# VectorE's multiplication by the inverse deviation, moved from the head of a step to the end of the step before

**Trace summary.** One profiled execution on the slowest core, in us unless ns is written; L12 is line 12 of the kernel. 1 busy time (PEld: TensorE's weight loads), 2 busy tenths in 40 slices (PEclk: granted clock), 3 DMA queues, 4 the chain that ended last, 5 costly groups with the idle time before them and its releaser, 6 DMA issues. The chain is left out here.

```text
span 2368.0 us, 47172 instructions
## 1 busy us (share of the span) xinstructions
PE 2090.8 (88%) x16800; PEld 1083.3 (46%) x16800; DVE 1666.4 (70%) x1943; ACT 1474.5 (62%) x3182; POOL 990.1 (42%) x861
## 2 busy tenths in 40 slices
PE   4799999999999764999999999867999999999996
PEld 2455555555555331333333433224555555555553
DVE  3778788888888365666666666137788888888883
ACT  4577777777767421365566566535677677677673
POOL 0576666666676020000000000006666666666660
PEclk8899999999999886799999999869999999999997
DMA  3011111111111013011011010000111111111111
GB/s 98 21 24 23 27 22 39 32 33 23 27 22 23 32 48 103 20 40 37 27 42 37 28 40 22 1 29 21 24 27 22 22 43 28 33 27 22 22 26 40
DMA packets 55879, 75.48 MB, mean 32 GB/s; under 512 B 8904, under 2 KB 28188, under 8 KB 55744
## 3 DMA queue, kind: packets, MB, share of 16 engines
q1 hardware_dynamic: 55744, 73.68, 11.9%
HBM read 30.79 MB, written 8.39 MB: 17 GB/s over the span
## 5 line engine op out<-in xcount | busy, mean ns | idle before, releaser
L1194 DVE TENSOR_REDUCE nm<-psr 128x1 f32<-128x640 f32 (+6 forms) x352 | 353.9, 1028 | 168.8 <-PE psr L837 167.2
L1524 POOL TENSOR_TENSOR t<-qkn,rope_n 128x512 f32<-128x512 f32 x256 | 395.2, 1565 | 83.0 <-DVE qkn L1010 83.0
L1511 POOL TENSOR_TENSOR pr<-pr,psum_e 128x512 f32<-128x512 f32 x256 | 261.5, 1043 | 368.0 <-DVE psum_e L988 367.7
L1365 ACT ACTIVATE pr<-ps,nmax 128x128 f32<-128x128 f32 x1024 | 278.6, 387 | 10.6 <-DVE nmax L1038 10.1
L646 PE MATMUL ps<-wqkv_s,hs 128*128 128x512 f32 x512 | 248.2, 608 | 26.4 <-DVE hs L969 9.1
L1353 ACT ACTIVATE prT<-psr 128x512 f32<-128x512 f32 x256 | 140.0, 597 | 194.4 <-PE psr L691 193.4
L1438 ACT ACTIVATE y_in<-ps 128x512 f32<-128x512 f32 x320 | 182.7, 597 | 123.3 <-PE ps L860 101.2
L1530 POOL TENSOR_TENSOR t<-t 128x512 f32<-128x512 f32 x128 | 221.6, 1731 | 86.6 <-DVE t L1020 78.5
L1438 ACT ACTIVATE t<-ps 128x512 f32<-128x512 f32 (+2 forms) x304 | 152.9, 530 | 136.0 <-PE ps L860 103.5
L1548 POOL COPY gel<-y_att 128x256 f32<-128x256 f32 x16 | 6.4, 402 | 529.6 <-PE ps L873 529.5
L1038 DVE TENSOR_REDUCE nmax<-ps 128x8 f32<-128x1024 f32 x128 | 155.9, 1218 | 71.8 <-PE ps L677 71.7
(11 more groups left out here) (152 smaller groups left out, 4247.5 us busy)
## 6 DMA issues: line engine op xcount, KB each, us to landing
vprev<-vown SPq DMA_DIRECT2D x260, 128.0 KB, 2.3
prT<-scratch SPq DMA_DIRECT2D x24, 144.0 KB
pr<-scratch SPq DMA_DIRECT2D x72, 48.0 KB
wqkv_s<-wqkv SPq DMA_DIRECT2D x4, 768.0 KB, 4.7
scratch<-qT SPq DMA_DIRECT2D x24, 128.0 KB, 2.4
scratch<-oT SPq DMA_DIRECT2D x24, 128.0 KB, 2.3
qkn<-scratch SPq DMA_DIRECT2D x20, 144.0 KB
vown<-scratch SPq DMA_DIRECT2D x60, 48.0 KB
```

The source lines that it names most:

```text
L1194: dve.tensor_reduce(nm[:, g % 2, heads[0]:heads[0] + len(heads), t], where[:, :, 0:(t + 1) * P] if 2 <= t < 4 else flat, axis=AX, op=ALU.m ...
L1365: last = act.activation(pr[:, u, j, :], ps_s[:, j // 4, (j % 4) * P:(j % 4 + 1) * P], ACT.Exp, bias=nmax[:, u, j:j + 1])
L1511: pool.tensor_tensor(half, half, psum_e[:, b % 2, 1, 4 * h:4 * h + 4].unsqueeze(2).broadcast_to([P, 4, P]), ALU.mult).then_inc(p_norm.sem, 1)
L1524: pool.tensor_tensor(dst, src, tab, ALU.mult).then_inc(t2_done.sem, 1)
```

**Timings so far.**

| | us |
|---|---|
| time, median of 3 (2370.28 to 2372.46) | 2370.67 |
| the profiled execution's own time | 2370.19 |
| its span in the profile | 2368.0 |
| TensorE matmul busy | 2090.8 (88%) |
| VectorE busy | 1666.4 (70%) |
| ScalarE busy | 1474.5 (62%) |
| GpSimd busy | 990.1 (42%) |

**Task.**

```python
def _layer(x, wqkv, qs, ksc, wo, lg, lb, w1, b1, w2, b2):
    ...
    k = l2norm(k) * ksc
    q, k = rotary_xpos(q, k)
    o = local_attention(q, k, v)
    o = o.transpose(0, 2, 1, 3).reshape(b, n, INNER)
    x = x + o @ wo
    h = shift_token(x)
    mu = h.mean(-1, keepdims=True)
    var = h.var(-1, keepdims=True)
    h = (h - mu) / jnp.sqrt(var + 1e-05) * lg + lb
    h = h @ w1 + b1
    a, g = jnp.split(h, 2, axis=-1)
    h = a * jax.nn.gelu(g, approximate=False)
    x = x + h @ w2 + b2
    return x
```

**Change tried.** The multiplication of the centred tokens by the inverse deviation leaves `layer_norm` (first slot, tile n-2) and becomes `scale_centred`, in the last slot of the step before, after the cosine products and ahead of the sum of q. The instruction and the two semaphores that it waits for are the same.

```diff
+                def scale_centred():
+
+                    if tile1 is None:
+                        return
+                    need(dve, rstd_done, *tile1, 1)
+                    need(dve, hc_done, *tile1, 1)
+                    dve.tensor_tensor(hc[:], hc[:], rstd[:], ALU.mult).then_inc(hn_done.sem, 1)
+
                 def layer_norm():
 
                     if tile2 is None:
                         return
-                    need(dve, rstd_done, *tile2, 1)
-                    need(dve, hc_done, *tile2, 1)
-                    dve.tensor_tensor(hc[:], hc[:], rstd[:], ALU.mult).then_inc(hn_done.sem, 1)
                     need(dve, hn_done, *tile2, 1)
                     need(dve, a_ps, *tile2, 0)
                     dve.wait_ge(w2_in, 48 * (tile2[0] + 1))
@@ -1136,6 +1141,8 @@
                         gated(2)
                     if s == 2:
                         layer_out()
+                    if s == 3:
+                        scale_centred()
                     if tile0 is not None:
                         rope_sum(s)
```

**Effect.** Change in run time: -0.33%.

The changed kernel takes 2363.34 us (median of 7 runs, 2360.69 to 2367.00); the kernel before took 2371.82 us beside it (7 runs, 2370.00 to 2372.66). The ratio is 0.9967, 95% interval 0.9955 to 0.9978: 0.33% or 8.5 us faster. The profiled execution's span is 2362.3 us, 5.7 us under the one before. TensorE's matmuls are busy for 2090.5 us (before 2090.8), VectorE for 1675.7 (1666.4), ScalarE for 1473.0 (1474.5) and GpSimd for 984.6 (990.1). VectorE is busier by 9 us in a kernel that is shorter: part of that time it stands still inside an instruction.

The account below looks back on a forecast made before the run. TensorE was taken as nearly full, held up once a step by the norm. Net 0.13 - 0.27 = -0.14 us a step, over 32 tiles -4.5 us; with part of the wait staying, 2368 us, range 2358 to 2377.

Parts of the forecast that it names:

- the main mechanism: At the end of each step, VectorE and GpSimd take turns at operands in memory; the second instruction stands still.
- The gap is mostly not won: VectorE's 1.16 us wait: multiplication finishes near 323.35, then the sum of q stands still, ending near 325.1.
- What VectorE saves: Ahead of hn on VectorE: the 0.21 us wait goes, and perhaps some of hn's 0.74 us.
- what TensorE's later wait is worth: TensorE's wait for GpSimd's normalised probabilities, 0.27 us, set against a gate 0.13 later: net -0.14 us a step.
- TensorE's late transposes bind in every step: Rival on TensorE's transposes: 32 x 0.13 = 4 us slower, more where hn had not waited, some 2377 us.
- VectorE keeps its turn for both instructions: Rival for the multiplication and sum of q on VectorE: hn over 1 us earlier, about 2358 us.

**Why the prediction was right, and where it was wrong.**

The forecast was 2368 us with a range of 2358 to 2377; measured were 2363.34. The time lies in the range and the main mechanism held, but "faster by over 0.2%", which came true, had been given a chance of 0.34, less than the 0.41 for "within 0.2%". The gain of 8.5 us was three times the forecast 2.7 us, because one term was mis-sized and another, with the opposite sign, was not foreseen. That the two partly cancel is luck: with the unforeseen loss at the end of each block taken out, the kernel took 2355.56 us, below the range.

**Main cause.** Two VectorE instructions of the same form (two operands in memory, 128 x 512: the multiplication and the sum that closes the rotation of q) take turns with GpSimd's sum of k (the same for k), and the one that comes second stands still behind it and takes 1.76 us instead of 0.69. The change only swaps which one that is. The swapped order brings VectorE's next step forward by 0.59 us (from 5.62 to 5.03 us after the last cosine product), and the time from one centring of the tokens to the next got shorter by 0.60 us where hn (the normed tokens times the norm's scale, the gate's input) lies in the program's loop, and by 0.2 where that step is unrolled: 13.7 us over both blocks. With the multiplication at the same late place but behind the sum of q the kernel took 2370.47 us, the time of before: the later place alone gained nothing, the gain goes with the order.

**"The gap is mostly not won": right.** I argued that the multiplication would stand in VectorE's wait of 1.16 us until GpSimd's sine product is done, that GpSimd's sum of k would then take its turn, and that the sum of q would stand still in place of the multiplication. The trace shows the multiplication at 1.16 us and the sum of q at 1.76. With the sum of k held back by a semaphore the sum of q took 0.68, and the kernel 2350.5 us. The Trainium skill, in "SBUF — State Buffer", section "Who interferes with whom", has a VectorE instruction with two inputs in SBUF contend with a GpSimd instruction that reads SBUF, and calls this contention an exclusive lock; the trace agrees, with the 1.77 and 1.76 us of whichever came second.

**What VectorE saves: half foreseen.** The 0.59 us have three parts. The wait for the multiplication's own semaphore ahead of hn, 0.21 us before, is gone, since the sum of q now stands between the two; with the overlap of consecutive starts that makes 0.29 (from the end of the pair to the start of hn: 0.21 before, -0.08 after). hn itself takes 0.62 in place of 0.74, which makes 0.13 up to the next start. And the pair ends 0.17 earlier, which I had not foreseen: an instruction that is released by GpSimd's end needs 0.72 us more (322.70 to 323.42), one that already stands waiting for its turn only 0.54 (321.49 to 322.03). The Trainium skill, in "VectorE: DVE Perf Modes", section "The TRN2 errata", gives (N+151)/0.96 ns for an fp32 `tensor_tensor` add. For 512 elements that is 691 ns, and 533 without the fixed part; the 0.69 us of an undisturbed sum of q agree, and the 0.54 us lie near the 533: an estimate by that page is that a waiting instruction has its fixed part behind it, which no run here tests. No run here took these three parts one by one.

**The step that failed: what TensorE's later wait is worth.** I had TensorE's gate start 0.13 us later, set against that a later wait for GpSimd's normalised probabilities at its idle time of 0.27 us, and called the net 0.14 us a step; measured were 0.60, and 0.2 in unrolled steps. The gate started 0.20 us earlier: the sum of q ended 0.17 us earlier than reckoned, and the gate started 0.93 us after the transposes of q and k, not 1.09. And the wait was worth more than its idle time. TensorE turns the probabilities after VectorE has made the reciprocal of their sum and GpSimd has multiplied by it, and this chain moved with VectorE: the reciprocal and GpSimd's multiplication started 0.59 us earlier, the third gate matmul behind the turned probabilities 0.58, and the step was 0.60 shorter. From the gate's start to its third matmul it took 4.97 us before, 4.59 after the change, and 4.21 in the kernel with the sum of k held back, where TensorE did not wait for the probabilities at all: that wait had held it up by as much as 0.76 us.

Two comparisons show that the gate's start did not set the step. In the unrolled steps the gate started 7.70 us after the centring before and 7.84 after the change, yet the reciprocal came at 9.57 in place of 9.78, the third gate matmul at 12.42 in place of 12.63, and the step was 0.2 us shorter. And with the sum of k held back the gate started 0.15 us later than in the changed kernel while the step lost another 0.43 us. So TensorE, busy for 43.04 of 45.00 us, still waited each step for a chain that begins at VectorE, which by its busy time had 8.8 us to spare.

**What was not foreseen: the drains.** I multiplied by 32 tiles as if each step were full. In the last rotating step of each block there are no projections to cover TensorE's wait for the later sum of q. There it stood idle for 1.81 us, its granted clock fell from 1.00 to 0.50, and the drain (the end of a block, where no next tile enters) took 2.3 us more, with about 1 us more behind it: 6.8 us in both blocks, half of what the full steps saved. With the order of before in those two steps alone the kernel took 2355.56 us, 7.8 under the changed kernel. How much of that is the late sum of q and how much the clock was not separated there. An estimate comes from the kernel with the sum of k held back, where the sum of q is early in both drains: the drain whose clock fell to 0.50 took 34.93 us (33.23 before the change), the one that kept 1.00 behind these waits took 33.58 (33.48), so the fall cost some 1.6 us.

**The rivals.** That TensorE's late transposes bind in every step, for 2377 us, did not happen. That VectorE keeps its turn for both instructions did not happen either: GpSimd stepped in between. Forced, by making the sum of k wait for the sum of q, that took 2350.5 us where I had named 2358 without working that price out.

Open is what binds once the sum of k is held back: only 0.43 of VectorE's 1.16 us came through, of which 0.23 show at the third gate matmul, and the trace shows ScalarE waiting 0.21 us for TensorE's third gate matmul, but no run tested it.

**What to carry to other kernels.**

When two engines take turns at operands in memory, filling a wait of one with an instruction of that kind can pass the wait on to the next instruction, as it did here; look for who stands waiting when the turn ends, and if the other engine's result is wanted later, make that engine wait. Read the pace of a step from the chain whose rows move by as much as the step does, not from the engine with the highest busy share, and do not take the idle time of a wait for what its removal is worth. And count the first and last steps of a pipeline by themselves: an order that is free while another tile's work covers it can cost several times its gain where nothing does.

**What was unexpected of the hardware.**

A VectorE instruction that already stood waiting for GpSimd ended 0.54 us after GpSimd did, where one that was released by a semaphore at the same event ended 0.72 us after it. A wait of TensorE of only 1.81 us, behind stretches in which it was half busy (1.08 of 2.00 us), came with a fall of the granted clock from 1.00 to 0.50; where the same wait was split into 0.33 and 0.47 us around transposes, the clock stayed at 1.00. With the sum of k held back, waits of 0.90 and 0.76 us came with a fall to 0.50 in one block, and waits of 0.75 and 0.93 us with none in the other, so the length of such a wait does not settle it. And hn, which reads one operand from memory, waited 0.21 us for its predecessor's semaphore in steps of the loop and not in the unrolled ones (0.04 us), and took 0.74 us there against 0.55; the runs do not show why.
